# Transposes through the DMA queue, scores ahead of o, and weight maxima shared through TensorE

### What does this kernel compute?

```
# x: 64 graphs of 128 rows x 384, f32; adj: 64 x 128 x 128, int32
xn   = layernorm(x)
q, k = xn @ W1.T + b1, xn @ W2.T + b2
att  = q @ k.T / 28
dia  = softmax(mask0(att)); prior = softmax(mask0(6 * adj))
f    = softmax(mask0(dia * prior))        # fusion
g1   = (f @ xn) @ W3.T + b3
p    = softmax(mask1(att))                # no-self
x1   = x + g1 + (p @ g1) @ W4.T + b4
xq   = int8(round(layernorm(x1) / 0.02))
out  = x1 + xq @ weight_t * 0.0002 + bias
```

### What was edited?

All transposes in the steps become DMA transposes, issued by SyncE on the queue of the loads and stores. Normalised x is split into halves before it is transposed: the high half by ScalarE, the low half by GpSimd (in the first step by VectorE). p and f are split likewise, and each is one DMA transpose of both halves. The scores of a step stand ahead of o in TensorE's list, and z stands behind the second q unit. x has four buffers rather than two and is loaded three steps ahead, its statistics are taken two steps ahead, and the bias is added in place rather than into a tile of its own. The lists of ScalarE, VectorE and GpSimd are put in a new order. The weights' maxima are spread over a row, transposed by TensorE and reduced by VectorE. The last step runs in the common form. Indentation is reduced below; for the steps of VectorE and GpSimd the new list is shown, and lines that are new or moved carry a plus.

```diff
+    def normalised_t(t, half, made, src, dst, into):
+        sp.wait_ge(ident_ready, 1)
+        sp.wait_ge(made, t + 2)
+        sp.wait_ge(s_ps, t + 0)
+        sp.dma_start_transpose(dst[:, 1 - half].rearrange("p c (g m) -> p (c g) m", g=G),
+                               src[:].rearrange("p c g m -> p (c g m)")).then_inc(into, 16)
...
+    def step(t, quarter, b, c):
+        half = quarter % 2
         if c:
             quantised_t(t, t - 1, (0, G))
+        if b:
+            p_t(t)
+        if within(t, 1):
+            normalised_t(t, half, xh_done, xh, xt_hi, xt_hi_in)
+        if b:
+            f_t(t)
+        if within(t, 1):
+            normalised_t(t, half, xl_done, xl, xt_lo, xt_lo_in)
+        if c:
             g = t.value - 2
...
             sp.wait_ge(masked_done, t + 1)
-            load(t, half, 2)
-    def store_group(g):
+            load_adj(t, half, 2)
+        if within(t, 3):
+            if b:
+                for i in range(G):
+                    sp.wait_ge(x1_done[i], t + 0)
+            load_x(t, quarter, 3)
...
+            if i == 0:
+                pe.wait_ge(y_max_ready, 1)
+                pe.transpose(max_bank[:, BY_Y], c_diag[:, BY_Y], ident[:]).then_inc(y_max_shared, 1)
         pe.wait_ge(bwide_ready, 2)
         summed(take(), D + 1, lambda k: bwide[:, 0, k, :], lambda k: w_in[:, 1, k, :])
...
-    def transposes_x(t, b):
...
-        pe.wait_ge(pn_done, t + 0)
-        for i in range(G):
-            mm = pe.transpose(pt_bank[late][:, P * i:P * (i + 1)], pn[:, i, :], ident[:])
-        mm.then_inc(pt_ps, 1)
-    def f_t(t, late=0):
+    def pf_t(t):
         pe.wait_ge(f_lo_done, t + 0)
-        for h in range(2):
-            for i in range(G):
-                mm = pe.transpose(ft_bank[late][:, P * (G * h + i):P * (G * h + i + 1)],
-                                  f_hl[:, h, i, :], ident16[:])
-        mm.then_inc(ft_ps, 1)
-    def pf_t(t, late=0):
-        pe.wait_ge(pt_lo_done, t + 0)
...
+    def step(t, quarter, b, c):
+        half = quarter % 2
         ys_and_q0(t, half, b, c)
+        q_unit(half, 1)
         if c:
             if t.peeled and t.value == 2:
                 pe.wait_ge(wq_ready, 1)
             z_units(t, range(G))
-        if b:
-            pe.wait_ge(scores_read, t + 0)
-            p_t(t)
-            f_t(t)
-        q_unit(half, 1)
+        q_unit(half, 2)
         if b:
             pe.wait_ge(q_lo_done[0], t + 1)
             pf_t(t)
-        pe.wait_ge(pt_lo_done, t + 0)
-        q_unit(half, 2)
-        transposes_x(t, b)
+            pe.wait_ge(scores_read, t + 0)
+        scores(t, half)
         if b:
             o_units(t, half, c)
-        scores(t, half)
...
-    def xt_high(t, half):
-        act.wait_ge(s_ps, t + 0)
-        for k in range(C):
-            act.wait_ge(xt_ps[k], t + 2)
-            nc.scalar.activation(xt_hi[:, 1 - half, k, :], xt_bank[k], ACT.Copy
-                                 ).then_inc(xt_hi_done[k], 1)
+    def x_high(t):
+        act.wait_ge(xn_done, t + 2)
+        act.wait_ge(xt_hi_in, landed(t, 1))
+        nc.scalar.activation(xh[:].rearrange("p c g m -> p g c m"),
+                             xn[:].rearrange("p g (c m) -> p g c m", c=C), ACT.Copy
+                             ).then_inc(xh_done, 1)
...
-    def p_t_high(t, late=0):
-        act.wait_ge(pt_ps, t + 0)
-        nc.scalar.activation(pt_hi[:], pt_bank[late], ACT.Copy, scale=PS).then_inc(pt_hi_done, 1)
-    def f_t_sb(t, late=0):
-        act.wait_ge(ft_ps, t + 0)
+    def p_high(t):
+        act.wait_ge(pn_done, t + 0)
+        act.wait_ge(pt_in, landed(t, -1))
+        nc.scalar.activation(p_hl[:, 0], pn[:], ACT.Copy, scale=PS).then_inc(p_hi_done, 1)
+    def pf_t_high(t):
+        act.wait_ge(gt_ps, t + 0)
         act.wait_ge(o_ps[G - 1], t - 1)
-        nc.scalar.activation(ft_hl[:].rearrange("p h g m -> p (h g m)"),
-                             ft_bank[late], ACT.Copy).then_inc(ft_done, 1)
...
+    def step(t, quarter, b, c):
+        half = quarter % 2
+        if b:
+            exps_att(t, DIA)
         act.wait_ge(o_ps[G - 1], t - 1)
         y_high(t, half, 0)
+        y_high(t, half, 1)
+        if b:
+            exps_att(t, NOSELF)
+        y_high(t, half, 2)
+        y_high(t, half, 3)
+        if t.peeled and t.value == 0:
+            weights_high()
         if c:
             act.wait_ge(nm2_done, t - 1)
             act.wait_ge(xq_done, t - 2)
             norm50(half, range(G))
-        y_high(t, half, 1)
-        y_high(t, half, 2)
-        if b:
-            exps_att(t, DIA)
-        y_high(t, half, 3)
+        if b:
+            exp_fused(t)
+        bounds(t, half)
+        if b:
+            p_high(t)
         y_high(t, half, 4)
-        if b:
-            exps_att(t, NOSELF)
         y_high(t, half, 5)
-        if b:
-            exp_fused(t)
+        if within(t, 1):
+            x_high(t)
+        if b:
+            f_high(t)
         y_high(t, half, 6)
         y_high(t, half, 7)
-        if b:
-            f_high(t)
         q_high(t, 0)
-        bounds(t, half)
...
-    def xt_low(t, half):
-        for k in range(C):
-            dve.wait_ge(xt_hi_done[k], t + 2)
-            nc.vector.tensor_tensor(xt_lo[:, 1 - half, k, :], xt_bank[k],
-                                    xt_hi[:, 1 - half, k, :], ALU.subtract
-                                    ).then_inc(xt_lo_done[k], 1)
...
+        def spread(n, lo, hi):
+            chain(nc.vector.tensor_reduce(top[:, n:n + 1], wmax[:, lo:hi], AX.X, ALU.max))
+            return nc.vector.tensor_copy(c_diag[:, n], top[:, n:n + 1].to_broadcast([P, P]))
+        spread(BY_Y, 0, 2 * C).then_inc(y_max_ready, 1)
...
+    def step(t, quarter, b, c):
+        half, prev = quarter % 2, 1 - quarter % 2
         y_low(t, half, 0)
+        if b:
+            sums_dia_prior(t)
+        y_low(t, half, 1)
+        if t.peeled and t.value == 0:
+            for i in range(G):
+                stats1(t, quarter, 1, i)
+            means1(t, 1)
+        if b:
+            sums_product(t)
+        keeps(t, half)
+        if b:
+            sums_noself(t)
+        y_low(t, half, 2)
+        y_low(t, half, 3)
+        if within(t, 2):
+            for i in range(G):
+                stats1(t, quarter, 2, i)
+            means1(t, 2)
         if c:
             dve.wait_ge(v2_done, t - 1)
             clip((0, G))
             dve.wait_ge(vc_done, t - 1)
             dve.wait_ge(xqt_loaded, landed(t, -2))
             quantise((0, G))
+        y_low(t, half, 4)
+        y_low(t, half, 5)
+        if b:
+            p_low(t)
+            fusion(t, prev)
+        y_low(t, half, 6)
+        y_low(t, half, 7)
+        prior(t, half)
         if t.peeled and t.value == 0:
             a_low()
+            bias_sum()
         if b:
             f_low(t)
         q_low(t, 0)
+        q_low(t, 1)
         if c:
             dve.wait_ge(x1b_done, t - 1)
             final(t, half, 0)
+        q_low(t, 2)
         if c:
+            for n in range(1, G):
+                final(t, half, n)
         if b:
             pf_t_low(t)
+        row_terms(t, half)
+        masked_scores(t)
         if b:
             dve.wait_ge(xb_done, t + 0)
             dve.wait_ge(ve2_done, t - 1)
             dve.wait_ge(mr2_done, t - 1)
+            x1_rows(t, quarter, 0)
+        row_maxima(t)
+        if b:
+            for n in range(1, G):
+                x1_rows(t, quarter, n)
+            for n in range(G):
+                row_stats(t, prev, n, n == G - 1)
             means2(t + 0, range(G))
...
+    def x_low(t, ahead):
+        pool.wait_ge(xh_done, t + (ahead + 1))
+        pool.wait_ge(xn_done, t + (ahead + 1))
+        pool.wait_ge(xt_lo_in, landed(t, ahead))
+        for i in range(G):
+            ins = nc.gpsimd.tensor_tensor(xl[:, :, i], xn[:, i].rearrange("p (c m) -> p c m", c=C),
+                                          xh[:, :, i], ALU.subtract)
+        ins.then_inc(xl_done, 1)
...
+    def step(t, quarter, b, c):
+        half = quarter % 2
+        if within(t, 1):
+            normalise(t, quarter, 1)
+        if b:
+            exps_product(t)
         if c:
             coefficients2(t, t - 1, (0, G))
+        if b:
+            p_norm(t)
+        if c:
             if not (t.peeled and t.value < 4):
                 pool.wait_ge(stored[half], slot_count(t, half, -4))
             x1_bias(half, (0, G))
         if b:
             f_norm(t)
+        if within(t, 1):
+            x_low(t, 1)
+            if t.peeled and t.value == 0:
+                pool.wait_ge(b34_ready, 1)
+                x_bias(t, quarter, 0)
+            x_bias(t, quarter, 1)
+        if within(t, 2):
+            coefficients1(t, 2)
...
-    pool.wait_ge(y_max_ready, 1)
-    nc.gpsimd.partition_all_reduce(wmax_all[:, 0:2 * C], wmax[:, 0:2 * C], P,
-                                   bass.bass_isa.ReduceOp.max).then_inc(y_max_shared, 1)
     normalise(Step(pool, 0, True), 0, 0)
-    pool.wait_ge(a_max_ready, 1)
```

(168 more changed lines are left out.)

281 lines of the change are left out of this document (99 added, 182 removed).

### What did one profiled run look like?

How to read it: one execution, slowest core, us unless ns; L and a number is a source line. 1 busy time by engine, 2 the same in 40 slices (tenths; PEclk the granted TensorE clock), 3 DMA queues, 4 the chain that set the end, 5 groups by cost and what they waited for, 6 DMA issues and landing times.

```text
span 524.1 us, 10321 instructions
## 1 busy us (share of the span) xinstructions
PE 486.6 (93%) x3379; PEld 303.1 (58%) x3379; DVE 460.1 (88%) x1149; ACT 333.0 (64%) x855; POOL 306.3 (58%) x428
## 2 busy tenths in 40 slices
PE   6559999999999999999999999999999999998664
PEld 4345556565666656565656666566666566565341
DVE  3338779999999999999999999999999999997865
ACT  3314584868767575848587675758485877758440
POOL 0120646666757566666667675666666776755444
PEclk9969999999999999999999999999999999999985
DMA  8400202132232223141322312231414123101034
GB/s 269 128 1 1 67 15 82 32 123 49 65 100 70 82 56 116 30 140 30 124 46 67 103 60 80 70 100 30 140 30 140 30 71 99 61 3 31 0 91 150
DMA packets 53053, 39.09 MB, mean 75 GB/s; under 512 B 26521, under 2 KB 53026, under 8 KB 53026
## 3 DMA queue, kind: packets, MB, share of 16 engines
q1 hardware_dynamic: 53008, 38.75, 25.7%
q10 hardware_dynamic: 18, 0.00, 0.0%
HBM read 19.88 MB, written 12.58 MB: 62 GB/s over the span
## 4 chain that ended last, share of the span: by engine, by line
DVE 33%; ACT 25%; PE 13%; POOL 10%; issue 7%; DMA 1%; POOLq 0%; DVEq 0%; ACTq 0%; SPq 0%
ACT ex L762 10%; PE ps L482 9%; DVE x L1043 6%; ACT w_in L809 5%; DVE st L1048 5%; ACT y_hi L757 5%; DVE w_in L1037 5%; PE ps L488 4%; DVE q_lo L1054 4%; DVE f L1145 3%; POOL rs L1337 3%; ACT fexp L796 3%; POOL fn L1392 3%; DVE mx_prior L1104 2%; ACT f_hl L818 2%
## 5 line engine op out<-in xcount | busy, mean ns | idle before, releaser
L482 PE MATMUL ps<-yw_hi,xt_hi 128*128 128x384 f16 (+1 forms) x384 | 125.2, 326 | 0.0
L482 PE MATMUL ps<-yw_hi,xt_lo 128*128 128x384 f16 (+1 forms) x384 | 124.9, 325 | 0.0
L482 PE MATMUL ps<-yw_lo,xt_hi 128*128 128x384 f16 (+1 forms) x384 | 124.9, 325 | 0.0
L757 ACT ACTIVATE y_hi<-ps 128x384 f16<-128x384 f32 (+1 forms) x128 | 56.9, 481 | 76.6 <-PE ps L482 76.5
L762 ACT ACTIVATE ex<-masked,ebias,k_att 128x128 f32<-128x128 f32 x192 | 92.1, 487 | 2.4 <-DVE ebias L1094 2.4
L1334 POOL TENSOR_SCALAR ve<-mv 128x4 f32<-128x4 f32 (+1 forms) x33 | 14.1, 428 | 105.4 <-DVE mv L1172 70.1
L1369 POOL TENSOR_TENSOR w_in<-x,brow 128x384 f32<-128x384 f32 x64 | 73.1, 1175 | 0.0
L1031 DVE TENSOR_TENSOR y_lo<-ps,y_hi 128x384 f16<-128x384 f32 (+1 forms) x128 | 68.5, 547 | 1.7 <-ACT y_hi L757 1.5
L1400 POOL TENSOR_TENSOR xb<-x_t,b 128x384 f32<-128x384 f32 x64 | 62.7, 1009 | 0.0
L1355 POOL TENSOR_SCALAR xn<-x_t,rs,nm 128x384 f32<-128x384 f32 x64 | 49.0, 776 | 9.9 <-issue 7.2
L482 PE MATMUL ps<-xt_lo,a_hi 128*128 128x512 f16 x144 | 54.6, 379 | 0.0
(11 more groups left out here) (135 smaller groups left out, 1164.1 us busy)
## 6 DMA issues: line engine op xcount, KB each, us to landing
x_t<-x SPq DMA_DIRECT2D x16, 768.0 KB, 4.7
out<-w_in SPq DMA_DIRECT2D x15, 768.0 KB, 3.6
adj_t<-adj SPq DMA_DIRECT2D x16, 256.0 KB, 4.9
w_in<-L_gnn_W SPq DMA_DIRECT2D x6, 192.0 KB, 3.8
w_in<-L_gnn_W SPq DMA_DIRECT2D x2, 576.0 KB, 8.8
out<-w_in SPq DMA_DIRECT2D x4, 192.0 KB, 2.9
brow<-L_gnn_b SPq DMA_DIRECT2D x2, 192.0 KB, 7.8
xqt<-xq SPq DMA_TRANSPOSE x17, 3.7
```

The costliest lines, as they stand in the source:

```text
L482: mm = pe.matmul(acc, st, mv, start=(opens and n == 0), stop=(closes and n == len(pairs) - 1))
L757: nc.scalar.activation(y_hi[:, half, i, lo:hi], ring_w[n % 4][:, 0:hi - lo], ACT.Copy).then_inc(y_hi_done[n], 1)
```

### What were the times without the change?

| | |
|---|---|
| time, median of 3 runs | 527.12 us (527.11 to 531.26) |
| profiled execution: own time, span | 526.8 us, 524.1 us |
| TensorE (PE) busy | 486.6 us, 93% |
| VectorE (DVE) busy | 460.1 us, 88% |
| ScalarE (ACT) busy | 333.0 us, 64% |
| GpSimd (POOL) busy | 306.3 us, 58% |
| in the step from 269.70 to 298.40 us | PE 28.65, DVE 27.52, ACT 19.90, POOL 19.00 us busy, granted TensorE clock 1.00, DMA 0.27 |
| from 20 to 40 us | PE 8.86, DVE 8.86, ACT 6.64, POOL 3.38 us busy |
| DMA, us from issue to landing | xqt transpose 3.7; x 4.7; out 3.6; adj 4.9 |

### Faster or slower?

The kernel now needs 11.6% more time.

The changed kernel takes 590.31 us (585.26 to 591.65 in four runs) against 527.15, a ratio of 1.1159 with a 95% interval of 1.1075 to 1.1243: 12% slower. The forecast was 508 us.

What follows compares the result with a forecast made beforehand. TensorE set the old pace; after the change VectorE is nearly as long and instruction order decides, with a step of 25.6 + 2.1 + 0.5 = 28.2 us. Sum: 527 - 7 (steps) - 13 (start) + 1 (end) = 508 us, range 495 to 521.

Steps and rivals of the forecast that it cites:

- The mechanism: Each step, before VectorE's low half of y6: waiting through fn 1.04, f_high 0.63 and the y_hi copy 0.48, some 2.1 us idle.
- a step of 28.2 us and 7 us gained: Middle steps: VectorE's 25.6 + 2.1 + 0.5 makes 28.2 us, keeping 0.5 of 2.5 us, 7 us over 14 steps.
- VectorE's work, 25.6 us: Each step: VectorE's 27.5 us loses three subtractions from PSUM, 1.9 us, leaving about 25.6 us.
- Small gaps, 0.5 us: Each step: 0.5 us of small gaps on VectorE, added to its work and its 2.1 us idle time.
- TensorE was to shed 2.5 us a step: Each step: transposes of x (1.53 us), p (0.5) and eight f16 ones (about 0.45) leave TensorE, which keeps 26.2 us.
- The start, 13 us gained: Before the steps: without reductions xn is ready near 18 us and two DMA transposes land near 28, 13 us gained.
- The end, 1 us lost: Kernel's end: DMA transposes in its serial chain lose about 1 us.
- The named rival: In 15 steps, late-landing transposes of f and x's low half cost 1.5 us each: step 29.7, kernel about 530; no own chance.

### Why was the prediction wrong?

Below, a step is the mean of 13 in the middle of the profiled execution. f_high is ScalarE's copy of the high half of f, fn is f as GpSimd normalises it, y6 and y7 are the last two of a step's eight y units, and x_low and x_bias are the low half of x and the addition of the bias, both new or moved work of GpSimd.

**The main cause is the place of one ScalarE instruction.** The changed kernel took 590.3 us. With f_high put behind the high halves of y6 and y7, and nothing else touched, it took 528.2, the same as the kernel before. So the rest of the change (DMA transposes, scores ahead of o, four buffers of x, the new start and end) comes out even. That place costs its 62 us together with two other things that are told below: in the changed order, taking GpSimd's load off or filling TensorE's pause also gave back 46 and 18 us.

**The mechanism was forecast, its size was not.** The prediction said that VectorE would idle 2.1 us a step while GpSimd makes fn, ScalarE f_high and then y_hi of y6. It idled 2.19. It concluded a step of 28.2 us and 7 us gained; the step was 32.96. The sum was: VectorE's work 25.6, the idle time 2.1, small gaps 0.5. Two of these terms failed: the work was 28.3, and the gaps were about 2.5 (32.96 less 28.3 and 2.19).

- *VectorE's work, 25.6 us.* A step that was looked at had 28.3 us. The prediction subtracted the three dropped subtractions (1.9 us) and left all other instructions at their old length. But GpSimd got x_low, four instructions of about 1 us, and x_bias now stood beside VectorE's SBUF work. The masking of the prior took 1.15 us for 0.74, f_low 1.48 for 0.69, and a comparison of four elements 0.99 for 0.43. With those two GpSimd tasks cut to one column the three took 0.74, 0.68 and 0.16 us, and the kernel 544.3. For these three, 1.8 of the 2.7 us, this is shown. The clipping and rounding of xq took about 0.5 us more as well (2.9 against 2.4), also with the two tasks cut; what lengthens them no run took apart. The Trainium skill says in "SBUF — State Buffer", section "SBUF: two separate sides", that VectorE and GpSimd take a shared port pair by an exclusive lock for a whole instruction, VectorE's instructions with two SBUF inputs among them. The trace agrees: 0.16 us of work takes 0.99 beside GpSimd adds of about 1.1 us.
- *Small gaps, 0.5 us.* They held a third cost, for which the prediction had no term: TensorE's clock. VectorE's lateness made TensorE stand before pf (2.33 us) and before the scores (0.71). After this stand the granted clock was 0.50, 1.2 GHz, and the scores took 3.9 us rather than 2.0. As the scores now stand directly ahead of VectorE's masking, VectorE waited for them, 17.0 us in 13 steps, and was later still in the next step. With ten products whose results nobody uses filling the pause, the clock stayed at 1.00 and the kernel took 572.0 us; such a step had 28.3 us of VectorE's work, the 2.19 and gaps of 0.9. The Trainium skill, in "TensorE: Matmul & The Clock Gate", section "What's actually happening", names two rates, 1.2 and 2.4 GHz; these rows show both.

By the runs, of the 32.96 us of a step: filling the pause leaves 31.30, so 1.7 us are the clock's. Moving f_high, in which the clock also stays at 1.00, leaves 28.49, so 2.8 us more are the place: by one step of each, VectorE idled 2.0 us less (1.1 for 3.1) and was busy for 0.8 less (27.46 for 28.29; the masking, for one, took 0.84 us for 1.15). GpSimd's load is worth 1.8 us while the idle time is there (31.30 with the pause filled against 29.53 with the load light, the clock at 1.00 in both), and 0.4 us once it is not, since VectorE then waits for ScalarE's q_hi. The parts share a loop and do not add: with either repair alone TensorE's longest wait for q_lo fell from 2.4 to 1.0 us, and the clock stayed at 1.00.

**TensorE was to shed 2.5 us a step; it shed 2.0, which was worth 0.2.** With f_high moved, TensorE was busy for 26.6 us a step, not 26.2, and the step was 28.49 us against 28.72. VectorE, 27.5 us busy as before the change, was the next limit: what it lost in subtractions it lost again in longer instructions.

**The start, 13 us gained, became 3.5.** The first y product came as forecast, 13 us earlier (25.6 us against 38.8; the prediction had put the old one at 41.7), and its high half was made at 27.3 us against 43.2. The prediction followed it no further. Seven units later the first q unit waited 6.7 us for a_low, the low half of its weights, which now stands behind the prior in VectorE's list. Measured at the first step's row maxima, 61.0 us against 64.5, little was left. With f_high moved, a_low of the first step put ahead of y_lo of y6 gave 5.4 us of the kernel back (528.2 to 522.8).

**The end, 1 us lost, was about 12.** From the row maxima of the last step but one, 466.1 us before and 518.6 after, to the end of the span it took 58.0 us before and 69.8 after; with f_high moved, still 68.2. The prediction did not see that the old last step had a list of its own, with the scores drawn forward: its row maxima came 22.9 us after those of the step before it, and 29.5 us in the common form. That is 6.6 of the 11.8 us; the other 5.1 came behind the last row maxima (40.2 us to the end against 35.1). No run took this apart, so the cause at the end stays open.

By these marks the whole loss of the profiled executions is accounted for: 3.5 us gained up to the first row maxima, 55.9 lost in the 14 steps behind them, 11.8 lost at the end, 64.2 in all. With f_high moved the three are 1.4 gained, 6.2 gained (3.8 of it in the first of the 14, which took 24.4 us for 28.3) and 10.2 lost: what the rest of the change gained, the end took.

**The named rival was the wrong one.** It had the kernel slower, at 530 us, by transposes that land late. With plain copies of the same bytes in their place the kernel took 588.7 us, and in the steps of the changed kernel no wait for one of these transposes shows: their landing was not what cost.

### What carries over to other kernels?

When lists are reordered, go through every instruction of the engine that paces the loop and ask what the engine that feeds it has to finish first; a copy that is ready to be made, behind one that waits for a chain back from the pacing engine, is an idle time in each step, and it is cured by swapping the two (here 62 us of 590). Price the instructions that stay, too: those that read SBUF beside new GpSimd work grew here, three of them by 1.8 us a step. And a pause of TensorE that looks harmless is not, if what follows it is on the path and runs at half the clock, as the scores did here behind a pause of 2.3 us.

### What was not expected of the hardware?

- A VectorE comparison on 4 elements per partition took 0.16 us with GpSimd's adds cut to one column and 0.99 us beside the whole ones; f_low on 512 took 0.68 and 1.48.
- Added TensorE work, 2.2 us a step, made the kernel 18 us faster, since the granted clock stayed at 1.00 and not 0.50 over the scores.
- SBUF to SBUF DMA transposes of 1024 to 1536 f16 columns landed in a median of 3.2 to 3.6 us, four to a step beside loads, stores and the transpose of xq (DMA share 0.44 to 0.51), without setting the pace.
